# An attention layer with a top-1 expert layer on one core: extra TensorE work in one-turn pieces, stack copies one a turn, rotation by partner-row copies

### What is the reference?

```python
x = x + _L0_attn_ref(_layernorm(x), qkv_w, qkv_b, proj_w, proj_b)
x = x + _L0_ffn_ref(_layernorm(x), gate_w, expert_w)

# attention: B, N, D = 4, 1024, 128; H, hd = 16, 8
qkv = x @ qkv_w.T + qkv_b                      # -> q, k, v per head
q = q * cos + _rotate_half(q) * sin            # rotate_half: [-upper half, lower half] of the 8
k = k * cos + _rotate_half(k) * sin
attn = softmax(einsum('abhqd,abhkd->abhqk', q, k) * hd ** -0.5)
out = einsum('abhqk,bhkd->abhqd', attn, v)
out = swapaxes(out, 1, 2).reshape(B, N, D) @ proj_w.T + proj_b

# experts: E = 8; scores = x @ gate_w.T; chosen = argmax
return x + einsum('bsef,bse->bsf', einsum('bsh,efh->bsef', x, expert_w), onehot)
```

### What does the change do?

- A table of turns, `turn_of`, places the preparation of each batch. The transposes of the normalised tokens, the v projection and the expert matmuls are cut into four pieces each, each with a turn of its own, and stand behind the score blocks of their turn instead of ahead of them.
- The projection and the expert sums go into `ps_s`, ScalarE copies them to SBUF, and GpSimd adds the residual (`x1`) and the two expert halves (`y`); before, they went into `ps_m` and VectorE added them.
- For batches 1 to 3 the second, rotated projection of q and k is gone: ScalarE copies the one projection out, four DMAs of 64x512 floats in all (`turned`) copy each row to its partner row, and GpSimd multiplies with cos and with a signed sin. The split into bf16 parts is a piece of its own, at a later turn.
- The 36 stack copies of a batch start at turn 76 of the batch before, one a turn; before, at turn 90, two a turn.
- The steps of a quad's tail get new turns: the spread of the reciprocals 4 turns behind their inversion instead of 3, the projection 5 turns behind the spread instead of 4, the experts over 7 turns, the store at turn 42 of the tail instead of 32.
- Weights and tables of the start are loaded into the exponential ring's buffers; the bias columns are loaded ahead of the weights.

```diff
-T_V, T_EXPERTS, T_TAIL = 2, 5, 8
+T_VALUES0, T_EXPERTS0, T_TAIL0 = (3, 5, 7, 9), (11, 13), 15
-B_STATS, B_XN, B_XT, B_QK, B_V, B_LOAD = 4, 8, 16, 32, 84, 90
-LOADS_A_TURN = 2
-Q_VALUES = LAG - 8
+Q_VALUES = LAG - 6
 Q_STAGE = LAG + 35
-Q_INVERT, Q_SPREAD, Q_NORM, Q_PROJ = Q_STAGE + 4, Q_STAGE + 7, Q_STAGE + 10, Q_STAGE + 11
-Q_X1, Q_Z, Q_ZT, Q_GATES = Q_STAGE + 12, Q_STAGE + 14, Q_STAGE + 17, Q_STAGE + 18
-Q_CHOOSE, Q_OH, Q_OHB, Q_MASK, Q_EXPERTS = Q_STAGE + 19, Q_STAGE + 20, Q_STAGE + 22, Q_STAGE + 25, Q_STAGE + 30
-Q_Y, Q_STORE = Q_STAGE + 31, Q_STAGE + 32
+Q_INVERT, Q_SPREAD, Q_NORM, Q_PROJ, Q_X1 = Q_STAGE + 4, Q_STAGE + 8, Q_STAGE + 11, Q_STAGE + 13, Q_STAGE + 15
+Q_STATS, Q_Z, Q_ZT, Q_GATES = Q_STAGE + 16, Q_STAGE + 17, Q_STAGE + 20, Q_STAGE + 21
+Q_CHOOSE, Q_OH, Q_OHB, Q_MASK = Q_STAGE + 22, Q_STAGE + 23, Q_STAGE + 25, Q_STAGE + 28
+Q_EXPERTS = Q_STAGE + 32
+Q_Y, Q_STORE = Q_STAGE + 40, Q_STAGE + 42
+def turn_of(work, b, n=0):
+
+    turns = {"load": (-120,), "stats": (-32, -31, -30, -29), "root": (-27,), "xn": (-25, -13), "xt": (-20, -18, 5, 10),
+             "qk": (-8, 13, 24, 54), "turned": (-7, 14, 25, 55), "rope": (-4, 19, 39, 60), "split": (7, 28, 51, 71), "v": (42, 44, 49, 53), "stack": (76,)}
...
+    return (b - 1) * BATCH_TURNS + turns[work][n]
...
+                for b in range(1, B):
+                    for n in range(4):
+                        if t == turn_of("turned", b, n):
+                            qk = n % 2
+                            sp.wait_ge(s_sfree, S_AT["qk", b, n] + 1)
+                            for j in range(PAIR):
+                                for low in range(2):
+                                    to, of = [j * ROW_TILE + (low ^ side) * ROW_TILE // 2 for side in range(2)]
+                                    sp.dma_start(rc[to:to + ROW_TILE // 2, qk, 1, :], rc[of:of + ROW_TILE // 2, qk, 0, :]).then_inc(s_turned[qk], 16)
...
-                    for n in range(LOADS_A_TURN):
-                        at = t * LOADS_A_TURN + n - ((b - 1) * BATCH_TURNS + B_LOAD) * LOADS_A_TURN if b else t * LOADS_A_TURN + n
...
+                    for at in [t - turn_of("stack", b)] if b else [2 * t, 2 * t + 1]:
...
+                            to = fill_s("qk", b, n)
+                            pe.wait_ge(s_sfree, S_AT["xt", b, 2 * f + 1] + 1)
+                            mm(to[:, 0:HALF], w_t[:, 2 * qk, :], xn_t[:, f * HALF:(f + 1) * HALF], start=True, stop=True).then_inc(s_sfull, 1)
...
+                for n in range(4):
+                    g = due(t, Q_EXPERTS + 2 * n, QUAD_TURNS, QUADS)
+                    if g is not None:
+                        u, half = divmod(n, 2)
+                        to = fill_s("experts", g, n)
+                        pe.wait_ge(t_zm, 2 * g + u + 1)
+                        for e in range(4):
+                            ins = mm(to[:, 0:D], zm[:, 4 * half + e, u * P:(u + 1) * P], ew_t[:, 4 * half + e, :], start=e == 0, stop=e == 3)
+                        ins.then_inc(s_sfull, 1)
...
-                g = due(t, Q_PROJ, QUAD_TURNS, QUADS)
-                if g is not None:
-                    pe.wait_ge(t_an, g + 1)
-                    to = fill_m("proj", g)
...
-                    to = fill_m("experts", g)
-                    pe.wait_ge(t_zm, 2 * g + 2)
-                    for u in range(2):
-                        for e in range(E):
-                            ins = mm(to[:, u * D:(u + 1) * D], zm[:, e, u * P:(u + 1) * P], ew_t[:, e, :], start=e == 0, stop=e == E - 1)
-                    ins.then_inc(s_mfull, 1)
```

More of the change, by code:

```diff
@@ L72, in score_ring @@
     for t in range(END):
[L73 to L77, removed]
+        if 0 <= t - LAG < UNITS:
+            yield "scores", t - LAG
+        for n in range(4):
+            if t == T_VALUES0[n]:
+                yield "v", 0, n
+        for n in range(2):
+            if t == T_EXPERTS0[n]:
+                yield "expert weights", n
+        if t == T_TAIL0:
             yield "tail weights",
@@ L81, in score_ring @@
             yield "rows", hq
[L82 to L92, removed]
+        for b in range(1, B):
+            for n in range(4):
+                if t == turn_of("xt", b, n):
+                    yield "xt", b, n
+                if t == turn_of("qk", b, n):
+                    yield "qk", b, n
+                if t == turn_of("v", b, n):
+                    yield "v", b, n
+        g = due(t, Q_PROJ, QUAD_TURNS, QUADS)
+        if g is not None:
+            yield "proj", g
         g = due(t, Q_ZT, QUAD_TURNS, QUADS)
@@ L95, in score_ring @@
             yield "zt", g
-        if 0 <= t - LAG < UNITS:
-            yield "scores", t - LAG
+        for n in range(4):
+            g = due(t, Q_EXPERTS + 2 * n, QUAD_TURNS, QUADS)
+            if g is not None:
+                yield "experts", g, n
 def max_ring():
@@ L168, in layer_kernel @@
         mhalf = sb("mhalf", [P, 1])
+        sign = sb("sign", [P, 1])
         zeros = sb("zeros", [P, PAIR, 2, UT])
@@ L210, in layer_kernel @@
         z_t = sb("z_t", [P, 2, 2 * P])
+        proj_sb = sb("proj_sb", [P, 2, D])
+        e_sb = sb("e_sb", [P, 2, 2, D])
         best = sb("best", [P, 2, 2])
@@ L351, in _ @@
                         sp.dma_start(out_rows(out, g, i), y[i * BLOCK:(i + 1) * BLOCK, g % 2, :, :]).then_inc(t_out[g % 2], 16)
-                for b in range(B):
-                    for n in range(LOADS_A_TURN):
-                        at = t * LOADS_A_TURN + n - ((b - 1) * BATCH_TURNS + B_LOAD) * LOADS_A_TURN if b else t * LOADS_A_TURN + n
[L356 to L360, removed]
+                for b in range(1, B):
+                    for n in range(4):
+                        if t == turn_of("turned", b, n):
[5 more added lines that the diff above has]
+                                    sp.dma_start(rc[to:to + ROW_TILE // 2, qk, 1, :], rc[of:of + ROW_TILE // 2, qk, 0, :]).then_inc(s_turned[qk], 16)
+                for b in range(B):
+                    for at in [t - turn_of("stack", b)] if b else [2 * t, 2 * t + 1]:
+                        if not 0 <= at < LOADS:
+                            continue
+                        if b and at == 0:
+                            sp.wait_ge(s_lo, 4 * b)
+                            sp.wait_ge(s_sfree, S_AT["scores", (b - 1) * BATCH_TURNS - 1 if b > 1 else QUAD_TURNS - 1] + 1)
+                        load_stack(sp, b, at)
             sp.wait_ge(t_out[0], 32 * (QUADS // 2))
@@ L367, in _ @@
             nc.gpsimd.memset(mhalf[:, :], -0.5)
+            nc.gpsimd.memset(sign[:, :], 1.0).then_inc(s_sign, 1)
+            pool.wait_ge(s_sign, 1)
+            for j in range(PAIR):
+                nc.gpsimd.memset(sign[j * ROW_TILE:j * ROW_TILE + ROW_TILE // 2, :], -1.0).then_inc(s_sign, 1)
+                pool.wait_ge(s_sign, j + 2)
             nc.gpsimd.memset(ones[:, :], 1.0).then_inc(s_ones, 1)
+            pool.wait_ge(s_ones, 1)
             nc.gpsimd.memset(zeros[:, :, :, :], 0.0)
@@ L380, in _ @@
             nc.gpsimd.tensor_copy(id_perm[:, :, :].rearrange("p r (j d a) -> p r j d a", j=PAIR, d=HD)[:, 0], ident_rot[:, 0, :].rearrange("p (a j d) -> p j d a", j=PAIR, d=HD))
-            nc.gpsimd.tensor_copy(id_perm[:, :, :].rearrange("p r (j d a) -> p r j d a", j=PAIR, d=HD)[:, 1], ident_rot[:, 1, :].rearrange("p (a j d) -> p j d a", j=PAIR, d=HD)).then_inc(s_idp, 1)
+            for j in range(PAIR):
+                for low in range(2):
+                    to, of = [slice((low ^ side) * HD // 2, ((low ^ side) + 1) * HD // 2) for side in range(2)]
+                    ins = nc.gpsimd.tensor_copy(id_perm[:, 1, :].rearrange("p (j d a) -> p j d a", j=PAIR, d=HD)[:, j, to, :], ident.rearrange("p (a j d) -> p j d a", j=PAIR, d=HD)[:, j, of, :])
+            ins.then_inc(s_idp, 1)
             nc.gpsimd.memset(pick[:, :, :, :, :], 0.0).then_inc(s_pick, 1)
@@ L456, in _ @@
                     split_max(hq)
[L457 to L467, removed]
+                for b in range(1, B):
+                    if t == turn_of("root", b):
+                        root(b)
+                    for f in range(2):
+                        if t == turn_of("xn", b, f):
+                            normalise(b, f)
+                    for n in range(4):
+                        if t == turn_of("rope", b, n):
+                            rotate(b, n)
+                        if t == turn_of("split", b, n):
+                            split(b, n)
                 g = due(t, Q_VALUES, QUAD_TURNS, QUADS)
@@ L480, in _ @@
                     nc.gpsimd.tensor_tensor(a_raw[:, g % 2, :], a_raw[:, g % 2, :], a_rden[:, g % 2, :], ALU.mult).then_inc(t_an, 1)
+                g = due(t, Q_X1, QUAD_TURNS, QUADS)
+                if g is not None:
+                    par = g % 2
+                    pool.wait_ge(s_sfree, S_AT["proj", g] + 1)
+                    pool.wait_ge(t_xb, g + 1)
+                    need(pool, t_y, g - 1)
```

(109 more changed lines are left out.)

204 lines of the change are left out of this document (75 added, 129 removed).

### Where does the old version spend its time?

The page is one execution under the profiler, slowest core; times in us unless marked ns, Lnnn a source line. Parts: engine busy times, 40 slices in busy tenths (PEclk is TensorE's granted clock), DMA queues, the critical chain, the costliest instruction groups (busy, mean ns, idle before and its releaser), DMA issues.

```text
span 1026.3 us, 13989 instructions
## 1 busy us (share of the span) xinstructions
PE 806.9 (79%) x5003; PEld 259.5 (25%) x5004; DVE 714.7 (70%) x1358; ACT 564.2 (55%) x646; POOL 330.5 (32%) x443
## 2 busy tenths in 40 slices
PE   3699888937989788874888888882898989889842
PEld 2222122302323232221323222230232322323222
DVE  2697886746887787763797877672889888797300
ACT  2215765635666666552666666561667666676830
POOL 4032425202252644501252453610404131322233
PEclk9857998978989999896999999896999999999986
DMA  6150000154100010134110101024310101010110
GB/s 127 23 105 1 2 18 13 26 73 78 38 27 18 7 26 19 32 50 80 28 43 22 23 23 23 22 39 72 58 23 22 23 22 23 22 23 22 24 42 26
DMA packets 48163, 35.67 MB, mean 35 GB/s; under 512 B 20213, under 2 KB 42621, under 8 KB 48093
## 3 DMA queue, kind: packets, MB, share of 16 engines
q1 hardware_dynamic: 47660, 33.59, 16.4%
q10 hardware_dynamic: 432, 1.18, 0.5%
HBM read 16.80 MB, written 2.42 MB: 19 GB/s over the span
## 4 chain that ended last, share of the span: by engine, by line
PE 37%; DVE 35%; DMA 9%; POOL 7%; issue 6%; SPq 4%; ACT 2%; POOLq 0%; ACTq 0%; DVEq 0%
DVE mx L716 30%; PE ps_o L888 11%; PE ps_m L809 7%; PE ps_m L911 6%; PE ps_s L871 6%; DMA rden_t<-rden 5%; PE ps_s L842 2%; SPq L266 2%; DMA a_rden<-rden_t 2%; POOL rc L413 1%; DMA b_cols<-in_L_attn_qkv_b 1%; SPq L321 1%; PE ps_m L896 1%; PE ps_m L903 1%; PE ps_s L752 1%
## 5 line engine op out<-in xcount | busy, mean ns | idle before, releaser
L716 DVE TENSOR_REDUCE mx<-ps_m 128x1 f32<-128x512 f32 x1024 | 639.2, 682 | 103.6 <-PE ps_m L809 101.3
L595 ACT ACTIVATE prob<-ps_s 128x1024 f32<-128x1024 f32 x512 | 504.4, 1023 | 317.1 <-PE ps_s L871 317.1
L809 PE MATMUL ps_m<-k_st,q_st 48*128 48x512 bf16 x1024 | 344.1, 406 | 35.9 <-DVE mx L716 20.4
L871 PE MATMUL ps_s<-q_st,k_st 51*128 51x512 bf16 x1024 | 297.2, 394 | 43.6 <-DVE mx L716 26.6
L888 PE MATMUL ps_o<-prob,v_ring 128*32 128x512 f32 x2048 | 284.4, 628 | 20.3 <-issue 19.8
L871 PEld LDWEIGHTS ps_s<-q_st,k_st 51*128 51x128 bf16 x1024 | 73.3, 96 | 276.7 <-ACT prob L595 151.3
L443 POOL TENSOR_TENSOR msp<-mneg,zeros 128x16 bf16<-128x16 f32 x32 | 7.1, 222 | 376.8 <-DVE mneg L720 376.8
L809 PEld LDWEIGHTS ps_m<-k_st,q_st 48*128 48x128 bf16 x1024 | 74.4, 95 | 181.1 <-DVE mx L716 165.1
L506 POOL TENSOR_TENSOR zm<-z_t,oh_bc 128x1024 f32<-128x1024 f32 x32 | 91.9, 2896 | 38.8 <-DMA oh_bc<-max_rows 37.6
L911 PE MATMUL ps_m<-ew_t,zm 128*128 128x128 f32 x512 | 62.9, 283 | 14.3 <-POOL zm L506 14.3
L896 PE MATMUL ps_m<-pw_t,a_raw 128*128 128x128 f32 x64 | 13.8, 349 | 69.2 <-POOL a_raw L480 69.2
(11 more groups left out here) (96 smaller groups left out, 430.4 us busy)
## 6 DMA issues: line engine op xcount, KB each, us to landing
oh_bc<-max_rows SPq DMA_DIRECT2D x16, 512.0 KB, 3.9
k_st<-split_sb SPq DMA_DIRECT2D x48, 128.0 KB
q_st<-split_sb SPq DMA_DIRECT2D x96, 64.0 KB
x_sb<-in_L_attn_x SPq DMA_DIRECT2D x8, 256.0 KB, 4.4
a_raw<-o_sb SPq DMA_DIRECT2D x64, 32.0 KB
xres<-in_L_attn_x SPq DMA_DIRECT2D x32, 64.0 KB, 2.3
a_rden<-rden_t SPq DMA_DIRECT2D x16, 128.0 KB
out<-y SPq DMA_DIRECT2D x32, 64.0 KB, 2.1
```

The lines of the kernel that those rows point to most:

```text
L595: nc.scalar.activation(prob[:, s % SLOTS, :, :].rearrange("p a q -> p (a q)"), src[:, :], ACT.Exp, scale=SCALE).then_inc(s_sfree, 1)
L716: nc.vector.tensor_reduce(mx[:, hq % 2, j, a, tile, half_k:half_k + 1], src[:, :], AX.X, ALU.max).then_inc(s_mfree, 1)
L809: mm(to[:, :], q_st[rows, par, half, 2 * hg + a, tile * P:(tile + 1) * P], k_st[rows, par, 2 * hg + a, half_k * HALF:(half_k + 1) * HALF], ...
L871: ins = mm(to[:, j * HALF:(j + 1) * HALF], k_st[rows, stack_of(g), 2 * hg + a, tile * P:(tile + 1) * P], q_st[rows, stack_of(g), half, 2 * ...
```

### What were the times without the change?

| | before |
|---|---|
| time, median of 3 runs | 1019.4 us (1019.18 to 1027.75) |
| profiled execution, its time | 1028.06 us |
| profiled execution, its span | 1026.3 us |
| TensorE matmul busy | 806.9 us (79%) |
| VectorE busy | 714.7 us (70%) |
| ScalarE busy | 564.2 us (55%) |
| GpSimd busy | 330.5 us (32%) |
| mean granted TensorE clock | 0.914 of full |
| the chain that ended last | PE 37%, DVE 35%, DMA 9%, POOL 7%, issue 6%, SPq 4% |

### What happened to the run time?

The kernel now needs 9.2% less time.

| | before | after |
|---|---|---|
| time, median | 1019.29 us (4 runs, 1017.88 to 1027.75) | 926.99 us (4 runs, 924.9 to 928.55) |
| ratio after to before | | 0.9077, 95% interval 0.9025 to 0.913 |
| span of the profiled execution | 1026.3 us | 925.0 us |
| TensorE matmul busy | 806.9 us (79%) | 791.6 us (86%) |
| VectorE busy | 714.7 us (70%) | 705.1 us (76%) |

A forecast was written before the change was run, and what follows sets the result against it. The prediction took TensorE and VectorE to bind the loop together, with three stalls behind the reciprocals' store. Its terms: 1019 - 50 - 12 - 12 - 32 + 3 = 916 us; it predicted 918 us, range 892 to 955.

The forecast's parts named there:

- the stack copies at half the rate and from an earlier turn: SyncE's queue: one copy a turn, begun 14 turns earlier, takes 17 us off each of three stalls, 50 us.
- The halved projections: TensorE: the rotated q/k projections go, halving 12 blocks of 1.93 us on the chain; saves 12 us.
- placing the preparation behind the score blocks, in pieces: Next batch's preparation in TensorE's order: should save as much as the halved projections, another 12 us.
- 2 us a quad, 32 us: Each of 16 quads, 49.7 us with TensorE busy 44.6, gets back 2 of the 5 us of slack.
- the expert block: Quad's tail: makes VectorE wait, 80.7 us over 16 quads with the end's 16.9; in pieces it hides behind the reduces.
- The end: The end's chain after the loop: grows by extra copies and adds, perhaps 3 us.

### Why was the prediction right in sign and 9 us too low?

The forecast was 918 us with a range of 892 to 955 (its terms add up to 916); the kernel took 926.99, 92 us less than before for 101 forecast. A quad below is 32 turns, in two halves of 16; the kernel has 16 quads, 12 of which also carry the preparation of the next batch.

**The main cause, as forecast: the stack copies at half the rate and from an earlier turn.** The kernel before put 36 copies of 64 and 128 KB on SyncE's one queue at two a turn, ten of 128 KB in one run of 6.5 to 6.9 us just ahead of a 16 KB store that the projection depends on; the store took 16.61, 14.93 and 16.30 us, and TensorE, in program order, stood up to 18.7 us. At one a turn, begun 14 turns earlier, the store took 2.8 to 3.8 us. With two a turn from turn 90 put back into the changed kernel it took 980.31 us (one run), 53.3 us more, of the 92 us gained. The prediction took 17 us off each of three stalls, 50 us; the three halves that hold them lost 55.5. On each DMA engine, says the Trainium skill in "DMA: Bandwidth & Descriptors", section "Queues, rings and completion order", descriptors of one queue are consumed in ring order. By that rule the store's time is that of what was put on the queue ahead of it, and the trace agrees, with 17.6 us at two a turn and 2.8 us at one.

The prediction named rate, start and later projection together. They are not equal. One copy a turn from turn 82, in the kernel before, gave 38.0 us (982.76 us, one run) and left the store at 7.0 us. The later projection without the new copies gave little: the three halves took 125.2 us for 130.8, as TensorE then waited 45.9 us for the row maxima, 6 KB copies on the same queue. How much of the 38 us is the rate and how much the start 8 turns earlier is not shown, as no run has one without the other.

**The halved projections: 12 us forecast, 6.0 measured.** Each of 12 blocks of 1.93 us was halved, and the prediction took all of it off the span. With both projections back the changed kernel took 932.97 us, half a microsecond a block; why only half is paid for is not shown.

**The step that failed: placing the preparation behind the score blocks, in pieces, should save 12 us.** The place gained nothing. With the expert pieces alone moved one turn later and everything left behind the score blocks the kernel took 906.8 us; with all extra work ahead of them it took 905.71. And the cut of v was worth 0.6 us. The preparation gained all the same what was forecast for it with the halved projections, 24 us: against the execution of the kernel before with two q/k blocks moved (1020.32 us), halves 1 to 5 and the unstalled ones up to 23 took 42.8 us less, the stretch up to the end of the first 16 turns, which took up work, 6.9 us more, and the quad's own gain in 12 quads is 12 us. Only 6.0 us of the 24 are the halved projections. That the term came out is luck: the other 18 us came with changes that were not run alone.

**The failed size, and the 9 us: 2 us a quad, 32 us.** A quad fell from 49.7 to 48.7 us, which is 16 us; the stalls gave back 5.5 of the missing 16, which leaves about the miss. The prediction said that the expert block, 3.8 us of matmuls, makes VectorE wait and would hide in pieces behind its row-maximum reduces. But each of the four pieces shares its turn with the matmuls with v: 1.16 us and 1.07 us run one after the other, and VectorE waits up to 1.32 us. With the pieces alone moved one turn later a quad took 47.1 us and the kernel 906.8 us. So 2.6 us a quad were there to be had, and this placement took 1.0.

**The clock.** The prediction had no term for it. From the end of the second half of the first quad to the last maximum the mean granted clock was 0.94 before and is 1.00 after the change. How it falls, in windows of 4 us of the kernel before (stretch, length, busy time of TensorE, its weight load, VectorE, ScalarE and GpSimd, then granted clock, DMA share and GB/s):

```profile
647.00:651.00 4.00, 2.86 (x13) 0.98 (x12) 0.51 (x1) 1.83 (x4) 0.92 (x1) 1.00 0.00 0
651.00:655.00 4.00, 3.86 (x18) 1.55 (x19) 2.56 (x7) 1.64 (x2) 3.77 (x5) 0.59 0.00 0
655.00:659.00 4.00, 2.94 (x14) 0.45 (x10) 3.90 (x8) 1.94 (x2) 2.60 (x3) 0.50 0.04 1
```

TensorE is busy for 2.86 of 4 us with a long q/k block and waits, and behind that the clock is at 0.50, the lower of its two levels, 1.2 GHz. The Trainium skill has the same two levels in "TensorE: Matmul & The Clock Gate", section "What's actually happening": half rate after idling, full rate once busy. The trace agrees on the levels, and its fall stands behind a stretch in which TensorE waited 1.14 us. The price is small: the half of 16 turns that ends with these windows took 32.1 us at a mean of 0.89, and 30.2 us at 0.98 in the kernel before with the stack copies at one a turn, where it does the same work. Outside the three stalls there are five such falls, so some 9 us in this execution, an estimate from those two; the stalls' own halves carry the rest of the low clock.

**Rest and end.** The end grew by 1.5 us, forecast 3. Of the 24 us of the preparation, 18 are left beside the halved projections. Fewer falls of the clock (after the change only one half behind the second has a mean under 1.00), the new turns and the statistics in parts were not run alone, and what each gave stays open.

### What carries over to other kernels?

A queue that carries bulk copies is a wait for every small transfer behind it: read from the trace what the queue drains (71 GB/s here), issue the bulk no faster, and start early enough that the largest copies are through before the small one comes. Look at the issues in the trace and not at the plan, since an engine that has waited issues all that was due in one run. Ask of every small transfer on that queue, since curing the first one only shows the next. When work is cut into pieces, look at what already stands in the turn they are given: two things of 1.1 us in one gap cost more than the same two in two gaps, and here moving four pieces by one turn was worth 20 us.

### What did the runs show that was not expected?

- Some 20 us were lost by a shared turn: the changed kernel took 926.99 us, 905.71 with the extra work ahead of the scores, 906.8 with the expert pieces one turn later.
- In the kernel before, moving two q/k blocks off the turn of the transposes of z (VectorE's longest wait from 4.1 to 2.3 us) changed nothing: 1020.49 us beside 1021.52.
- Granted clock and time part company: the changed kernel with the copies at two a turn had a mean of 0.925 and took 980.31 us, the kernel before with one a turn had 0.943 and took 982.76.
